# Adding the attention mask on TensorE or GpSimd by group, and another order of loads at the openings of two feed-forward stages

### Which function is being tuned?

```python
# third block (L2), 16 heads of 32, F = 2048
scores = jnp.einsum('bhqd,bhkd->bhqk', q / math.sqrt(HEAD_DIM), k)
scores = scores + attention_bias
scores = jnp.where(src_mask, -jnp.inf, scores.astype(jnp.float32))
probs = jax.nn.softmax(scores, axis=-1).astype(v.dtype)
ctx = jnp.einsum('bhqk,bhkd->bhqd', probs, v)
ctx = ctx.transpose(0, 2, 1, 3).reshape(B, S, D)
x = x + (ctx @ Wo + bo)
h = _ln(x) * g2 + beta2
ff = _gelu2(h @ W1 + b1) @ W2 + b2
return x + ff
...
# fourth block (L3)
attn_out = ctx @ Wo + bo
x1 = x + attn_out
h2 = layernorm(x1, gamma2, beta2)
ff = jax.nn.gelu(h2 @ W1 + b1, approximate=False) @ W2 + b2
x2 = x1 + ff
g = gate_score[:, None, None]
return x + g * (x2 - x)
```

### Which lines change?

In the biased attention the units whose mask GpSimd adds are chosen by group. In groups in which GpSimd makes no mask numbers (12 of 16) it also adds the mask for the second unit of the first head, so TensorE's identity product is left for one unit of eight there; in the other four groups the split stays as it was.

At the opening of each feed-forward stage Wo comes in four loads with a semaphore each, ScalarE and VectorE split each quarter as it lands, after the first attended tile, and TensorE awaits each quarter alone. The third and the fourth attended tile of the first block are loaded into the two halves of the activation buffer, which stands idle then, and are issued at once, after the rows and ahead of the constants and the first weights. The output bias (in the second layer also the gate) is loaded ahead of the rows on a semaphore of its own, which GpSimd awaits in place of all constants. The diff, without most of its context lines:

```diff
@@ -100,13 +100,14 @@
-    def __init__(self, kernel, groups):
+    def __init__(self, kernel, groups, first_in=None):
+        self.first_in = first_in
         self.groups, self.loaded, self.split = groups, kernel.weights_loaded, kernel.weights_split
...
         for g, group in enumerate(groups):
-            kernel.weight_loads[g] += len(group)
+            kernel.weight_loads[g] += len(group) if not (first_in and g == 0) else 0
             kernel.weight_pieces += len(group)
@@ -114,11 +115,14 @@
     def load(self, sp, g):
-        for source, _, _, raw, _ in self.groups[g]:
-            sp.dma_start(raw, source).then_inc(self.loaded[g], DMA)
+        for i, (source, _, _, raw, _) in enumerate(self.groups[g]):
+            landed = self.first_in[i] if self.first_in and g == 0 else self.loaded[g]
+            sp.dma_start(raw, source).then_inc(landed, DMA)
     def high_part(self, act, g, i):
-        if i == 0:
+        if self.first_in and g == 0:
+            act.wait_ge(self.first_in[i], DMA)
+        elif i == 0:
             act.wait_ge(self.loaded[g], DMA * (self.loads_before[g] + len(self.groups[g])))
@@ -223,7 +227,6 @@
         RING, WEIGHTS = 8, 4
-        SUMMED = HG - 1
         sb = lambda name, shape, dt=F32: memory.enter_context(nc.sbuf_tensor(f"{name}0", shape, dt))
@@ -263,9 +266,15 @@
-        by_pool = lambda u: place(u)[1] >= HG - SUMMED
-
-        sums_before = lambda it, u: it * 8 * SUMMED + sum(by_pool(x) for x in range(u))
+        def by_pool(it, u):
+            makes_masks = it == 0 or it % G == G - 1 and it < NBG - 1
+            _, j, half = place(u)
+            return j > 0 or half == 1 and not makes_masks
+        def sums_before(it, u):
+            return sum(by_pool(g, x) for g in range(it) for x in range(U)) + sum(by_pool(it, x) for x in range(u))
@@ -376,7 +385,7 @@
                     bank = SCORES[u % 2]
-                    if not by_pool(u):
+                    if not by_pool(it, u):
                         if g == 0 and j == 0:
@@ -384,7 +393,7 @@
                         mm = pe.matmul(psum[:, bank + i, :], q_pair[:, pair % 2, j, P * half:P * (half + 1)],
-                                       k_stack[:, g % 2, j, 512 * i:512 * (i + 1)], start=by_pool(u), stop=True)
+                                       k_stack[:, g % 2, j, 512 * i:512 * (i + 1)], start=by_pool(it, u), stop=True)
                     mm.then_inc(scored, 1)
@@ -445,7 +454,7 @@
                     need(dve, exped, number - 1)
-                    if by_pool(u):
+                    if by_pool(it, u):
                         dve.wait_ge(summed, sums_before(it, u) + 1)
@@ -1985,12 +1994,13 @@
-        groups = [[(chunks("Wo")[:, at:at + 2, :], *(part[:, at:at + 2, :] for part in wo), 1.0) for at in (0, 2)]]
+        groups = [[(chunks("Wo")[:, at:at + 1, :], *(part[:, at:at + 1, :] for part in wo), 1.0) for at in range(DC)]]
         for g in range(FC // 4):
...
                            (chunks("W2")[:, outer_at, :], *(part[:, outer_at, :] for part in w2), 1.0)])
-        weights = Weights(self, groups)
+        wo_in = [sem(f"wo_in{c}") for c in range(DC)]
+        weights = Weights(self, groups, wo_in)
         ctx_h, ctx_l, ctx_t = self.split_tensor(memory, f"ff_ctx{layer}", [P, 2, DC, P])
@@ -2005,6 +2015,8 @@
         ctx_in, rows_in = [sem(f"ctx_in{i}") for i in range(2)], [sem(f"rows_in{i}") for i in range(2)]
+        ctx_first = [sem(f"ctx_first{t}") for t in (2, 3)]
+        early_in = sem("early_constants_in")
         ctx_high, ctx_low = sem("ctx_high"), sem("ctx_low")
@@ -2021,17 +2033,29 @@
         target = self.out if final else self.rows[1]
-        constants = [(bo[:, :], ins[pre + "bo"].partition_broadcast(P)), (b2[:, :], ins[pre + "b2"].partition_broadcast(P)),
+        early = [(bo[:, :], ins[pre + "bo"].partition_broadcast(P))]
+        constants = [(b2[:, :], ins[pre + "b2"].partition_broadcast(P)),
                      (b1[:, :], ins[pre + "b1"]), (gamma[:, :], ins[pre + ("gamma2" if final else "g2")]),
...
         if final:
-            constants.append((gate[:, :], ins["gate"].partition_broadcast(P)))
+            early.append((gate[:, :], ins["gate"].partition_broadcast(P)))
         constants_in, constants_all = self.constants_by(len(constants))
...
         SPLIT = (1, 2, 5, 8)
+        opens = lambda n, t: n == 0 and t >= 2
+        ctx_raw = lambda n, t: (act_full[:, t - 2, :].rearrange("p (c t) -> p c t", c=DC) if opens(n, t)
+                                else ctx_t[:, t % 2, :, :])
+        def ctx_landed(n, t):
+            if opens(n, t):
+                return ctx_first[t - 2], DMA
+            return ctx_in[t % 2], DMA * (n * TT // 2 + t // 2 + 1 - (n > 0))
@@ -2055,9 +2079,10 @@
-                splits(0)
                 for f in range(FC):
                     ahead(eng, 0, 0, 0, f)
+                    if f == SPLIT[0]:
+                        splits(0)
                     if f == 12:
@@ -2080,10 +2105,11 @@
                 def load_ctx(sp, n, b, half, t):
-                    need(sp, out_done, n * TT + t - 1)
+                    if not opens(n, t):
+                        need(sp, out_done, n * TT + t - 1)
                     at = TB * half + P * t
-                    sp.dma_start(ctx_t[:, t % 2, :, :], self.attended[layer][bass.ds(b * D, D), at:at + P]
-                                 .rearrange("(c p) t -> p c t", p=P)).then_inc(ctx_in[t % 2], DMA)
+                    sp.dma_start(ctx_raw(n, t), self.attended[layer][bass.ds(b * D, D), at:at + P]
+                                 .rearrange("(c p) t -> p c t", p=P)).then_inc(ctx_landed(n, t)[0], DMA)
@@ -2092,14 +2118,21 @@
                         load_ctx(sp, n, b, half, 1)
+                        if first:
+                            for dst, src in early:
+                                sp.dma_start(dst, src).then_inc(early_in, DMA)
                         load_rows(sp, n, b, half)
                         if first:
+                            load_ctx(sp, n, b, half, 2)
+                            load_ctx(sp, n, b, half, 3)
                             for dst, src in constants:
...
                     if f in (4, 7):
-                        load_ctx(sp, n, b, half, (f + 2) // 3)
+                        if not first:
+                            load_ctx(sp, n, b, half, (f + 2) // 3)
                         if first:
+                            sp.wait_ge(out_done, (f - 1) // 3)
                             for g in ((2,) if f == 4 else (3, 4)):
@@ -2140,13 +2173,13 @@
                 def output(n, t):
-                    if isinstance(n, int) and n == 0 and t == 0:
-                        pe.wait_ge(weights.split, weights.until(0))
                     pe.wait_ge(ctx_low, n * TT + t + 1)
...
                     for c in range(DC):
+                        if n == 0 and t == 0:
+                            pe.wait_ge(weights.split, weights.until(0) - DC + c + 1)
                         mm = product(pe, psum[:, OUTPUT[t % 2], :], (ctx_h[:, t % 2, c, :], ctx_l[:, t % 2, c, :]),
@@ -2205,9 +2238,9 @@
                         t = SPLIT.index(f)
-                        act.wait_ge(ctx_in[t % 2], DMA * (n * TT // 2 + t // 2 + 1))
+                        act.wait_ge(*ctx_landed(n, t))
                         need(act, out_done, n * TT + t - 1)
-                        act.activation(ctx_h[:, t % 2, :, :], ctx_t[:, t % 2, :, :], ACT.Copy).then_inc(ctx_high, 1)
+                        act.activation(ctx_h[:, t % 2, :, :], ctx_raw(n, t), ACT.Copy).then_inc(ctx_high, 1)
                     if f == 13:
@@ -2236,6 +2269,8 @@
                         t = f - 5
+                        if n == 0 and t == 0:
+                            pool.wait_ge(constants_in, constants_all)
@@ -2257,7 +2292,7 @@
-                pool.wait_ge(constants_in, constants_all)
+                pool.wait_ge(early_in, DMA * len(early))
                 schedule(pool, ahead, step, next_stage=lambda f: head.pool(pool, f, (inner_done, FC * NB)))
@@ -2278,6 +2313,7 @@
                             if isinstance(n, int) and n == 0:
+                                dve.wait_ge(early_in, DMA * len(early))
                                 dve.wait_ge(constants_in, constants_all)
@@ -2306,7 +2342,7 @@
                         dve.wait_ge(ctx_high, n * TT + t + 1)
-                        dve.tensor_tensor(ctx_l[:, t % 2, :, :], ctx_t[:, t % 2, :, :], ctx_h[:, t % 2, :, :].bitcast(F32),
+                        dve.tensor_tensor(ctx_l[:, t % 2, :, :], ctx_raw(n, t), ctx_h[:, t % 2, :, :].bitcast(F32),
                                           ALU.subtract).then_inc(ctx_low, 1)
...
```

### What did one profiled run look like?

One profiled execution on the slowest core, in us unless ns is written; L12 is line 12 of the kernel. 1 busy time (PEld: TensorE's weight loads), 2 busy tenths in 40 slices (PEclk: granted clock), 3 DMA queues, 4 the chain that ended last, 5 costly groups with the idle time before them and its releaser, 6 DMA issues. The chain is left out here.

```text
span 4179.1 us, 70280 instructions
## 1 busy us (share of the span) xinstructions
PE 3962.9 (95%) x25256; PEld 3031.6 (73%) x25320; DVE 2579.2 (62%) x4888; ACT 2074.8 (50%) x3792; POOL 1341.8 (32%) x1073
## 2 busy tenths in 40 slices
PE   5999899999999979999999999899999789999999
PEld 3777566666666658888888778666666568888887
DVE  8996788888888864333333434488888753333332
ACT  4342788888888852111111223588889721111211
POOL 2110788888798832222222100000000011111111
PEclk8999999999999989999999999999999989999999
DMA  6877999999999960101111288633343230000000
GB/s 219 300 280 286 354 335 331 339 331 333 342 328 338 317 206 26 35 31 31 31 33 44 95 303 296 221 140 133 122 148 111 92 106 31 31 31 31 31 31 21
DMA packets 388114, 714.66 MB, mean 171 GB/s; under 512 B 32164, under 2 KB 184740, under 8 KB 387768
## 3 DMA queue, kind: packets, MB, share of 16 engines
q1 hardware_dynamic: 385992, 708.32, 48.2%
q10 hardware_dynamic: 1776, 1.84, 0.1%
HBM read 517.07 MB, written 192.98 MB: 170 GB/s over the span
## 5 line engine op out<-in xcount | busy, mean ns | idle before, releaser
L2267 DVE TENSOR_TENSOR ff_act_l<-ff_act_full,ff_act_h 128x512 fp32r<-128x512 f32 x256 | 219.5, 857 | 992.9 <-POOL ff_act_h L2235 992.9
L561 POOL TENSOR_TENSOR bias<-bias,mask 128x1024 f32<-128x1024 f32 x384 | 813.1, 2154 | 12.2 <-DMA bias<-bias 10.0
L2201 ACT ACTIVATE ff_act_full<-psum,ff_b 128x512 f32<-128x512 f32 x256 | 176.6, 690 | 1249.6 <-PE psum L92 1249.6
L454 DVE CUSTOM_DVE_ANT_0 shifted<-psum,bias 128x1024 f32<-128x1024 f32 x512 | 620.6, 1212 | 51.4 <-PE psum L386 43.5
L508 ACT ACTIVATE weights<-shifted,least 128x1024 f32<-128x1024 f32 x512 | 590.0, 1152 | 70.4 <-DVE least L454 63.7
L2235 POOL TENSOR_SCALAR ff_act_h<-ff_act_full 128x512 fp32r<-128x512 f32 x256 | 163.8, 640 | 1249.9 <-ACT ff_act_full L2201 1249.9
L396 PE MATMUL psum<-ident,weights 128*128 128x128 f32 x4096 | 556.3, 279 | 2.9 <-ACT turned L516 1.5
L396 PEld LDWEIGHTS psum<-ident,weights 128*128 128x128 f32 x4096 | 445.2, 141 | 155.7 <-issue 132.8
L900 ACT ACTIVATE weights<-shifted,least 128x896 f32<-128x896 f32 (+7 forms) x512 | 395.4, 772 | 71.4 <-DVE least L842 64.5
L463 DVE COPY turned<-psum 128x512 f32<-128x512 f32 x512 | 352.5, 688 | 101.3 <-PE psum L396 101.3
L90 PE MATMUL psum<-ff_w_h,ff_act_h 128*128 128x512 f32 x1024 | 402.5, 393 | 1.5 <-DVE ff_act_l L2267 1.5
(11 more groups left out here) (297 smaller groups left out, 7325.2 us busy)
## 6 DMA issues: line engine op xcount, KB each, us to landing
bias<-bias SPq DMA_DIRECT2D x512, 512.0 KB, 5.8
k_stack<-k_stack_rows SPq DMA_DIRECT2D x128, 512.0 KB, 6.8
q_stack_rows<-out_h SPq DMA_DIRECT2D x128, 256.0 KB, 2.6
q_stack_rows<-out_l SPq DMA_DIRECT2D x128, 256.0 KB, 2.7
k_stack_rows<-out_h SPq DMA_DIRECT2D x128, 256.0 KB, 3.0
k_stack_rows<-out_l SPq DMA_DIRECT2D x128, 256.0 KB, 3.1
q_pair<-q_stack_rows SPq DMA_DIRECT2D x64, 512.0 KB, 6.6
q_stack<-q_stack_rows SPq DMA_DIRECT2D x64, 512.0 KB, 5.4
```

Of the source, the lines that this page charges most:

```text
L454: dve.tensor_tensor_reduce(out=shifted[:, u % 2, :], in0=psum[:, bank:bank + 2, :].rearrange("p b n -> p (b n)"), in1=bias[:, u % RING, :] ...
L561: pool.tensor_tensor(bias[:, u % RING, :], bias[:, u % RING, :], mask[:, tile, :], ALU.add).then_inc(summed, 1)
```

### How long did it take before?

| what | value |
|---|---|
| time, median of 3 runs | 4182.16 us (4180.64 to 4186.59) |
| the profiled execution's own time | 4180.86 us |
| its span in the trace | 4179.1 us |
| TensorE matmul busy | 3962.9 us, 95% of the span |
| VectorE busy | 2579.2 us, 62% |
| ScalarE busy | 2074.8 us, 50% |
| GpSimd busy | 1341.8 us, 32% |
| line 561, mask added to bias on GpSimd, x384 | 813.1 us, 2154 ns each |
| line 454, bias added and minimum taken on VectorE, x512 | 620.6 us, 1212 ns each |

### Faster or slower?

Change in run time: -0.49%.

The changed kernel takes 4162.65 us (median of 5 runs, 4159.78 to 4163.26) against 4181.69 us before (4179.54 to 4186.59); the ratio is 0.9951, 95% interval 0.9938 to 0.9964. That is 19 us less. The forecast was 35 us less, 4147 us: the direction and the range held, but only little more than half of the gain came.

The account below looks back on a forecast made before the run. The prediction took TensorE to set the pace in the biased attention and to wait for split tiles at the feed-forward openings. Gains of 18 + 9 + 8 = 35 us gave 4147 us, range 4132 to 4168.

Parts of the forecast that it names:

- TensorE bounds the attention, and the mask product lies on the path: Biased attention: TensorE works without a pause at full clock, so all 18 us of removed mask products count.
- 0.38 us a unit, 18 us in all: Biased attention: a mask product costs TensorE 0.38 us (1.82 against 1.44 us a unit); 48 units fewer give 18 us.
- GpSimd keeps up, narrowly: Biased attention: a seventh addition of 2.12 us fits GpSimd's 3.10 us idle time per pair, leaving 0.6 us.
- The strongest way to a slower kernel: Attention: GpSimd's 3.10 us wait stays, the seventh addition adds 2.1 us to each of 48 pairs; about 4266 us, no chance given.
- 5 us off each first wait at the openings: Feed-forward openings: Wo in quarters takes an estimated 5 us off TensorE's first waits of 14.2 and 16.5 us.
- The later waits of 4.3 and 5.2 us go with the early tiles: Feed-forward openings: TensorE's later waits mostly go, as tiles three and four no longer queue behind weights.
- the output bias awaited alone would keep this chain off the end: Feed-forward openings: awaiting only the output bias lets GpSimd begin early and keeps VectorE's normalisation chain off the end.
- In the second opening VectorE's normalisation chain binds: Second layer's opening: VectorE's normalisation chain binds before the last tile, so about 8 us is gained there.

### Why was the prediction right in direction and too large in size?

The kernel became 19 us faster, 35 were forecast. The main cause of the gain is the one that was named first: TensorE no longer makes the mask product for 48 units of the biased attention, where it sets the pace, and that attention went from 1032.2 to 1020.3 us. With this part alone put back it was 1031.4 us. The rest came from the openings of the feed-forward stages, 5.0 us and 1.0 us in the traces compared (8.3 and 9.5 us together in two other traces with the same code there). In the traces compared, 11.0 us of what is missing from the forecast lie in the openings and 6.1 us in the attention.

**TensorE bounds the attention, and the mask product lies on the path: right.** In groups that make no masks the results come 16.38 us apart, where it was 16.70.

**0.38 us a unit, 18 us in all: mis-sized, 0.32 us and 15.4 us.** The 0.38 was read from the one unit that loses its product. The unit behind it became 0.06 us longer (2.49 against 2.43), so the pair of row tiles, which is what repeats, is 0.32 us shorter, and 48 of them are 15.4 us. The joints described next took 3.9 us of that. The Trainium skill, in "TensorE: Matmul & The Clock Gate", section "Wait — 56ns, not 53.3ns?", has 215.7 ns from start to start for products of 512 columns at full clock. By that page, as an estimate, two products would be 0.43 us; the trace gives 0.32 us for the pair, and the measurement decides.

**GpSimd keeps up, narrowly: right within a group, wrong at its joints.** In a steady pair the seventh addition went into its wait, which fell from 3.10 to about 0.65 us; the forecast was 0.6. But GpSimd works six units ahead, and this head start was left out. At the end of the three inner mask-making groups it has both the two conversions and the next group's seventh addition between one result and the next, twice in a row: 18.2 us of work each time, against a pair of 16.7. At the three joints together VectorE waited 3.9 us for it and TensorE 3.4 us behind VectorE. With the same number of units, but the seventh additions moved two pairs earlier at these joints, the attention took 1016.4 us, 3.9 us less, and the whole split was worth 15.8 us. The strongest way to a slower kernel, in which GpSimd's wait stays and the seventh addition adds 2.1 us to each of 48 pairs, did not come: the wait was slack.

**5 us off each first wait at the openings: right as a wait, worth nothing by itself.** TensorE's first wait fell by 5.0 and 5.9 us. Yet with Wo in quarters and the output bias awaited alone, and only the third and fourth attended tiles loaded as before, the openings took 45.1 and 50.7 us, against 44.8 and 51.0 before the change. In the first opening TensorE started 5.4 us sooner and met the third tile at the same time as ever, 22.4 us after the last result (22.3 before). Adding the first wait and the later ones as independent terms was the failed step: they are stations of one chain, and its end was set by the later tiles.

**The later waits of 4.3 and 5.2 us go with the early tiles: right as a cause, wrong as a sum.** The forecast was that TensorE's waits behind the first one would mostly go once the third and fourth tiles were loaded early. Without the early tiles the openings gained nothing, so the gain needs them; early tiles without Wo in quarters were not run, so whether they carry it alone is not shown. With both the first opening took 38.4 to 39.8 us in three traces of the same code, 5.0 to 6.4 us less than before, and the second 47.4 to 50.0 us, 1.0 to 3.6 us less. The waits did not vanish: 4.0 us was left in the first opening and 9.0 us in the second. One cause is that VectorE splits the third tile only behind its first sum. In the first opening that sum awaits the rows (GpSimd's bias on them started 15.6 us after the last result), and some 1.7 of the 4.0 us, an estimate, are spent behind it; the rest is the tile's own landing and splitting. In the second the sum awaited all constants and started 21.8 us after the last result (20.1 and 20.9 us in the two other traces), where it had started after 20.5 us before the change, held by TensorE's first tile. That the output bias awaited alone would keep this chain off the end was wrong for the second layer, where VectorE still awaited the rest.

**In the second opening VectorE's normalisation chain binds: foreseen, and under-priced.** With the second bias loaded early and the rest of the constants not awaited, the first sum started 4.3 us sooner than in the changed kernel and that opening fell from 50.0 to 45.9 us, below the 47.4 to 50.0 us of the three traces. With the third tile loaded ahead of the rows and split ahead of the first sum TensorE's 9.0 us wait for it disappeared, yet the opening took 47.7 us, inside that spread. So the largest wait of TensorE in the opening of the changed kernel was, but for 0.6 to 1.4 us, not what ended it (from its first sum on the opening lasted 26.8 us, against 27.4 to 28.2 us with the wait); VectorE's start was.

**The order of loads.** The Trainium skill, in "DMA: Bandwidth & Descriptors", section "Queues, rings and completion order", says that on each DMA engine descriptors are consumed in ring order. The traces agree as far as they go: the third tile reached ScalarE 22.4 us after the last result when it was issued behind the first weights, and 16.4 us after it when it was issued ahead of them. Behind the weights it also came no sooner when it was issued sooner: 22.4 us after the last result where the load was issued at 13.9 us, 22.3 us where it was issued at 17.5 us.

What stays open: why the second opening differs by 2.6 us between traces with the same code there. In those three the start of the first sum moved along, 20.1, 20.9 and 21.8 us for 47.4, 49.1 and 50.0 us, so 1.7 of the 2.6 us come with the landing of the constants, which that sum awaits; what moves the loads was not tried. Why the unit behind the relieved one grew by 0.06 us was not tried either.

### What carries over to other kernels?

Price a removed product by the period that repeats (here a pair of row tiles), not by the one unit that lost it, and check a helper engine's load at every joint between modes with its head start counted: here a steady load of 96% (0.65 us of wait in 16.38) hid stretches at 109% (18.16 of 16.7 us). Where several waits stand in a row at a stage's opening, do not add them up: find the chain that ends it and see which station holds it next, on whichever engine, when the first wait goes. Before an engine is given early data, look at what its program does ahead of using them; here the split of an early tile stood behind a sum that awaited constants, and these were queued behind the early tiles.

### What did the runs show of the hardware?

The granted clock falls in the openings. In the changed kernel's first opening the windows view shows TensorE's products at 0.50 of full speed, 1.2 GHz, at the start, at 1.00, 2.4 GHz, by the second tile, and at 0.50 again for the third tile, after an idle stretch of 4.0 us (columns: window, length, busy us and instructions of PE, PEld, DVE, ACT and POOL, granted clock, DMA share, GB/s):

```profile
1507.40:1510.70 3.30, 3.06 (x6) 2.00 (x7) 2.10 (x4) 2.52 (x4) 0.00 (x0) 0.50 0.99 254
1511.50:1515.20 3.70, 3.67 (x16) 2.63 (x14) 0.00 (x0) 0.00 (x0) 0.33 (x1) 1.00 1.11 352
1519.20:1524.40 5.20, 5.20 (x12) 4.12 (x13) 2.11 (x4) 1.65 (x1) 1.08 (x1) 0.50 1.05 390
```

Twelve products took 5.2 us at the lower level, and sixteen took 3.7 us at the upper. So, as an estimate, the 4.0 us wait cost TensorE some 2.4 us more than its length (12 x (5.2 / 12 - 3.7 / 16) = 2.4). Where the third tile was split ahead of the first sum, TensorE stood only 1.38 us there, and the products behind it ran at 1.00 (23 of them in 5.4 us).
